# A token router whose statistics, gate matrix and first rows are made in the feed-forward ahead of it, and whose inverse list is built with other operands

**Trace summary.** One profiled execution on the slowest core, in us unless ns is written; L12 is line 12 of the kernel. 1 busy time (PEld: TensorE's weight loads), 2 busy tenths in 40 slices (PEclk: granted clock), 3 DMA queues, 4 the chain that ended last, 5 costly groups with the idle time before them and its releaser, 6 DMA issues. The chain is left out here.

```text
span 1294.5 us, 24361 instructions
## 1 busy us (share of the span) xinstructions
PE 1056.7 (82%) x9655; PEld 915.2 (71%) x9656; DVE 810.9 (63%) x1476; ACT 669.9 (52%) x1095; POOL 380.2 (29%) x319
## 2 busy tenths in 40 slices
PE   5979996997993896766899589677689959489996
PEld 4658886996992475655799447465579959389996
DVE  5695664548648549975654664997665566635554
ACT  5573632433422556884555255688455535455553
POOL 1000001004004418990100141799010021045553
PEclk9899997998996997997899799799899975689998
DMA  8040002000000000011000000001100049344441
GB/s 281 1 137 1 1 1 102 1 1 1 1 1 1 1 9 28 27 46 34 1 1 1 1 0 9 27 27 44 37 1 1 1 177 375 132 144 141 136 134 50
DMA packets 45658, 68.42 MB, mean 53 GB/s; under 512 B 5793, under 2 KB 37298, under 8 KB 45428
## 3 DMA queue, kind: packets, MB, share of 16 engines
q1 hardware_dynamic: 39224, 45.39, 10.3%
q0 software_dynamic: 4992, 19.54, 4.7%
q10 hardware_dynamic: 1344, 2.11, 0.4%
HBM read 46.02 MB, written 17.73 MB: 49 GB/s over the span
## 5 line engine op out<-in xcount | busy, mean ns | idle before, releaser
L1190 ACT COPY at_area<-at_work 128x512 f32<-128x512 f32 (+1 forms) x136 | 91.3, 710 | 91.7 <-PE at_work L1298 38.2
L52 DVE TENSOR_TENSOR ml_rT<-ml_r_in,ml_rT 128x512 fp32r<-128x512 f32 x64 | 44.2, 690 | 91.7 <-ACT ml_r_in L1611 91.5
L1610 ACT ACTIVATE ml_rT<-ml_f,cols 128x512 fp32r<-128x512 f32 x64 | 44.3, 693 | 86.0 <-PE ml_f L47 86.0
L2198 PE MATMUL moe_up<-moe_hsT,moe_w_up 128*128 128x128 f32 x624 | 77.6, 279 | 0.0
L2198 PEld LDWEIGHTS moe_up<-moe_hsT,moe_w_up 128*128 128x128 f32 x624 | 74.5, 195 | 0.1
L2212 PE MATMUL moe_dn<-moe_w,moe_aT 128*128 x312 | 73.8, 380 | 0.0
L1338 PE MATMUL at_work<-l_k_room,at_area 32*32 32x128 f32 x2048 | 48.1, 294 | 30.4 <-DVE l_t_room L1475 28.1
L45 PE MATMUL ml_f<-ml_w,ml_rT 128*128 128x256 f32 x256 | 72.5, 283 | 0.0
L47 PE MATMUL ml_f<-ml_w,ml_rT 128*128 128x256 f32 x256 | 72.4, 283 | 0.0
L46 PE MATMUL ml_f<-ml_w,ml_rT 128*128 128x256 f32 x256 | 72.4, 283 | 0.0
L1298 PE MATMUL at_work<-w_qk,at_area 128*128 128x512 f32 x128 | 62.9, 648 | 10.9 <-ACT at_area L1186 10.9
(11 more groups left out here) (326 smaller groups left out, 3331.1 us busy)
## 6 DMA issues: line engine op xcount, KB each, us to landing
moe_w<-in_moe_w SPq DMA_DIRECT2D x16, 512.0 KB, 9.8
row_dram<-X SPq DMA_DIRECT2D x16, 512.0 KB, 5.2
l_k_room<-at_area SPq DMA_DIRECT2D x128, 32.0 KB, 1.8
row_dram<-moe_hrow SPq DMA_DIRECT2D x8, 512.0 KB, 7.7
X<-in_x SPq DMA_DIRECT2D x6, 512.0 KB, 10.0
rows<-mod_rows_dram SPq DMA_DIRECT2D x1, 3072.0 KB, 11.1
w_ffn<-in_w_ffn SPq DMA_DIRECT2D x1, 2048.0 KB, 15.7
l_k_room<-in_w SPq DMA_DIRECT2D x2, 1024.0 KB, 4.9
```

The costliest lines, as they stand in the source:

```text
L1190: return act.copy(out, in_)
L1610: act.activation(rT[:, n % RING, 0, :], f1[:, n % 2, :], ACT.Relu, bias=c.cols[:, col:col + 1])
L2198: last = pe.matmul(up[:, j % 2, m, :], w_up[:, j % 2, k, m * P:(m + 1) * P], hsT[:, j % 2, k, :], start=(k == 0), stop=(k == KD - 1))
```

**Starting point.**

| what | value |
|---|---|
| median of 3 runs | 1291.0 us (1287.4 to 1291.22) |
| the profiled execution | 1296.28 us |
| its span in the trace | 1294.5 us, mean granted TensorE clock 0.905 |
| busy: PE, DVE, ACT, POOL | 1056.7, 810.9, 669.9, 380.2 us |
| last feed-forward product (PE) | ends at 1046.4 us |
| block of the router | 1050.9 to about 1130 us |
| tiles of the experts | from there to the end |

**Reference program.**

```python
# second feed-forward of the layer before (h2: 4096 x 256)
x = skip2 + relu(h2 @ W1.T + b1) @ W2.T + b2
# modulated layernorm, router, experts
h = layernorm(x) * (1 + scale) + shift
x_red = h @ w_red                                   # 256 -> 16
wg_n = wg / max(norm(wg, axis=1), 1e-4)             # 8 experts x 16
gates = softmax(x_red @ wg_n.T, axis=1)
scores, idx = max(gates, axis=1), argmax(gates, axis=1)
o = gelu(h @ W1[idx] + b1[idx]) @ W2[idx] + b2[idx]
out = x + gate * o * scores
```

**Modification.** The statistics (`router_look`, `router_root`, `router_shift`) of the first four groups, the norm of the gate and its folded matrix, the normalization of the first two groups, and the stores of `X` of seven groups are issued inside `mlp`. The norm's root is a power on GpSimd and no ScalarE root. The buffers for normalized rows are two rows of `rows1` that are free by then. The choice runs on groups 0 to 3 after the modulation of group 6, and on groups 4 to 7 at the end; the gates of the first three groups are written ahead of the second choice's end. In the inversion the one-hot of the rows is the stationary operand (four buffers, float32r), the moving one is the one-hot of the tiles times the token's number, which is kept in two parts (place in the tile, 1 to 128, and the rest, a multiple of 128) so that float32r holds each exactly; their sums are added behind it, and no transpose follows.

```diff
+def router_look(c, dve, q):
+    if q >= 1:
+        dve.wait_ge(c.shared("rt_seen"), q)
+    for t in range(TJ):
+        last = dve.bn_stats(c.rt_stats[:, t, :], c.X[:, q * TJ + t, :])
...
+    for t in range(TJ):
+        last = dve.bn_aggr(c.rt_mv[:, q % 4, t, :], c.rt_stats[:, t, :])
+    last.then_inc(c.shared("rt_seen"), 1)
+def router_root(c, pool, q):
...
+    pool.tensor_scalar(c.rt_ve[:], c.rt_mv[:, q % 4, :, 1], EPS, None, ALU.add).then_inc(c.shared("rt_eps"), 1)
+    pool.wait_ge(c.shared("rt_eps"), q + 1)
+    pool.tensor_tensor(c.rt_rs[:, q % 4], c.rt_ve[:], c.mhalf[:, 0:TJ], ALU.pow).then_inc(c.shared("rt_root"), 1)
+def router_shift(c, dve, q):
...
+def router_normalize(c, act, q):
+    act.wait_ge(c.shared("rt_shifted"), q + 1)
+    for t in range(TJ):
+        last = act.activation(c.rt_xhat[q % 2][:, t, :], c.X[:, q * TJ + t, :], ACT.Identity,
+                              bias=c.rt_shift[:, q % 4, t:t + 1], scale=c.rt_rs[:, q % 4, t:t + 1])
+    last.then_inc(c.shared("rt_normal"), 1)
...
 def mlp(c, h, own):
+        @block.sync
+        def _(sp):
+            if h == 1:
+                sp.dma_start(w_redT[:], d["w_redT"]).then_inc(g_loaded, 16)
+                sp.dma_start(wgT[:], d["wgT"]).then_inc(g_loaded, 16)
+                store_x(c, sp, B - 1)
+            for b in range(B - 1):
+                sp.wait_ge(x_done, h * 2 * B + 2 * b + 2)
+                store_x(c, sp, h * B + b)
...
         def _(act):
+            if h == 1:
+                for q in range(2):
+                    router_normalize(c, act, q)
...
         def _(pe):
+            def gate(m):
+                if m == 0:
...
+                    pe.matmul(tp[0:GR, 0, 0:E_], ones[:], wsq[:], start=True, stop=True).then_inc(norm_ready, 1)
+                if m == 6:
+                    pe.wait_ge(wg_ready, 1)
+                    for k in range(KD):
+                        last = pe.matmul(tp[:, 1, k * E_:(k + 1) * E_], w_redT[:, k * P:(k + 1) * P], wgT[:],
+                                         start=True, stop=True)
+                    last.then_inc(product_ready, 1)
...
         def _(dve):
+            def router(b, m):
+                if (b, m) in LOOK:     # [(0, 1), (0, 3), (1, 0), (1, 7)]
+                    router_look(c, dve, LOOK.index((b, m)))
+                if (b, m) in SHIFT:    # [(0, 7), (1, 1), (2, 0), (2, 4)]
+                    router_shift(c, dve, SHIFT.index((b, m)))
...
 def moe(c, out):
         def _(act):
+                    normalize(2)
...
                     for q in range(QS):
                         take_turned(q)
-                        if q + 2 < QS:
-                            normalize(q + 2)
+                        if q + 3 < QS:
+                            normalize(q + 3)
+                        if q == 5:
+                            exponentials(0)
+                        if q == 6:
+                            gates(0)
+                    gates(1)
+                    gates(2)
+                    exponentials(1)
+                    for q in range(3, QS):
+                        gates(q)
+                    act.wait_ge(one_hot, 1)
+                    act.wait_ge(const_ready, 3)
+                    act.activation(place_in_tile[:, :, 0, :], in_tile, ACT.Copy, scale=place[:, 0:1]
+                                   ).then_inc(place_ready, 1)
         def _(pe):
-                        last = pe.matmul(np_[0:NT, 0:P], in_tile[:, t, :], in_row[:, t // 8 % 2, t % 8, :],
+                        last = pe.matmul(np_[:, 0:2 * NT], in_row[:, t // 8, t % 8, :],
+                                         place_in_tile[:, t].rearrange("p a n -> p (a n)"),
                                          start=(t == 0), stop=(t == TILES - 1))
...
-                    pe.wait_ge(invs_ready, 1)
-                    pe.transpose(tp[:, 0, 0, 0:NT], invs[:], c.ident[0:NT, 0:NT]).then_inc(tokens_ready, 1)
         def _(dve):
                     for q in range(QS):
                         modulate(q)
+                        if B <= q + 3 < QS:
+                            router_shift(c, dve, q + 3)
+                        if q + 4 < QS:
+                            router_look(c, dve, q + 4)
+                        if q == 6:
+                            dve.wait_ge(const_ready, 3)
+                            dve.wait_ge(carry_ready, 2)
+                            choice(0)
+                    choice(1)
...
-                    dve.tensor_tensor(in_tile, in_tile, number[:].unsqueeze(2).broadcast_to([P, TILES, NT]),
-                                      ALU.mult).then_inc(in_tile_ready, 1)
+                    dve.tensor_tensor(place_in_tile[:, :, 1, :], in_tile, rest[:].unsqueeze(2).broadcast_to([P, TILES, NT]),
+                                      ALU.mult).then_inc(rest_ready, 1)
                     for n in range(4):
-                        if n >= 2:
-                            dve.wait_ge(in_row_used, n - 1)
-                        dve.tensor_tensor(in_row[:, n % 2], row_of[:, 8 * n:8 * n + 8].unsqueeze(2).broadcast_to([P, 8, P]),
+                        dve.tensor_tensor(in_row[:, n], row_of[:, 8 * n:8 * n + 8].unsqueeze(2).broadcast_to([P, 8, P]),
```

More of the change, by code:

```diff
@@ L126, in lasting, with dram_rows @@
     c.rows1 = c.sb("rows1", [P, B, 6, DM])
+    c.rt_stats = c.sb("rt_stats", [P, TJ, 6])
+    c.rt_mv = c.sb("rt_mv", [P, 4, TJ, 2])
+    c.rt_ve = c.sb("rt_ve", [P, TJ])
+    c.rt_rs = c.sb("rt_rs", [P, 4, TJ])
+    c.rt_shift = c.sb("rt_shift", [P, 4, TJ])
+    c.w_gate = c.sb("w_gate", [P, KD, E_])
+    c.rt_xhat = [c.rows1[:, :, n, :] for n in range(2)]
+    c.row_dram = c.nc.dram_tensor("row_dram", (TILES * P, 3 * DM), F32, kind="Internal").ap()
+QS = 2 * B
+def dram_rows(c, q, part):
+    h, b = q // B, q % B
+    at = b * S + h * TJ * P
+    return c.row_dram[at:at + TJ * P, part * DM:(part + 1) * DM].rearrange("(t p) n -> p t n", p=P)
@@ new lines, in store_x @@
+def store_x(c, sp, q):
+    sp.dma_start(dram_rows(c, q, 1), c.X[:, q * TJ:(q + 1) * TJ, :]).then_inc(c.shared(f"x_stored{q // B}"), 16)
+def router_look(c, dve, q):
[3 more added lines that the diff above has]
+        last = dve.bn_stats(c.rt_stats[:, t, :], c.X[:, q * TJ + t, :])
+    last.then_inc(c.shared("rt_looked"), 1)
+    dve.wait_ge(c.shared("rt_looked"), q + 1)
+    if q >= 4:
+        dve.wait_ge(c.shared("rt_shifted"), q - 3)
+    for t in range(TJ):
+        last = dve.bn_aggr(c.rt_mv[:, q % 4, t, :], c.rt_stats[:, t, :])
+    last.then_inc(c.shared("rt_seen"), 1)
@@ new lines, in router_root @@
+def router_root(c, pool, q):
+    pool.wait_ge(c.shared("rt_seen"), q + 1)
+    if q >= 1:
+        pool.wait_ge(c.shared("rt_root"), q)
+    if q >= 4:
+        pool.wait_ge(c.shared("rt_normal"), q - 3)
+    pool.tensor_scalar(c.rt_ve[:], c.rt_mv[:, q % 4, :, 1], EPS, None, ALU.add).then_inc(c.shared("rt_eps"), 1)
+    pool.wait_ge(c.shared("rt_eps"), q + 1)
+    pool.tensor_tensor(c.rt_rs[:, q % 4], c.rt_ve[:], c.mhalf[:, 0:TJ], ALU.pow).then_inc(c.shared("rt_root"), 1)
+def router_shift(c, dve, q):
+    dve.wait_ge(c.shared("rt_root"), q + 1)
+    if q >= 4:
+        dve.wait_ge(c.shared("rt_normal"), q - 3)
+    dve.scalar_tensor_tensor(c.rt_shift[:, q % 4], c.rt_mv[:, q % 4, :, 0], -1.0, c.rt_rs[:, q % 4], ALU.mult, ALU.mult
+                             ).then_inc(c.shared("rt_shifted"), 1)
@@ L1564, in mlp @@
     STEPS = B * MF
+    x_done = sem("x_done")
+    if h == 1:
+        w_redT = c.sb("w_redT", [GR, DM], ctx=own)
+        wgT, wsq = c.sb("wgT", [GR, E_], ctx=own), c.sb("wsq", [GR, E_], ctx=own)
+        ones = c.sb("ones", [GR, GR], ctx=own)
+        g_loaded, ones_ready, wsq_ready, norm_ready = sem("g_loaded"), sem("ones"), sem("wsq"), sem("norm")
+        clear_ready, inv_ready, wg_ready, product_ready = sem("clear"), sem("inv"), sem("wg"), sem("product")
     def nth(n):
@@ L1587, in _ @@
                 pool.tensor_tensor(rs[:, b % 2], ve[:], c.mhalf[:, 0:TJ], ALU.pow).then_inc(rstd_ready, 1)
+                if h == 1 and b == 2:
+                    for q in range(2):
+                        router_root(c, pool, q)
+            if h == 1:
+                pool.memset(ones[:], 1.0).then_inc(ones_ready, 1)
+                for q in range(2, B):
+                    router_root(c, pool, q)
+                pool.wait_ge(clear_ready, 1)
+                pool.tensor_tensor(wsq[:], wsq[:], c.mhalf[0:GR, 0:E_], ALU.pow).then_inc(inv_ready, 1)
         @block.scalar
@@ L1673, in _ @@
                         turn(b + 1)
+                    if h == 1 and b == B - 1:
+                        gate(m)
                 if n == LAG:
@@ L1721, in finish @@
                 dve.wait_ge(sum_order, h * 2 * B + i + 1)
-                dve.tensor_tensor(xs, xs, y, ALU.add)
+                dve.tensor_tensor(xs, xs, y, ALU.add).then_inc(x_done, 1)
+            def router(b, m):
[3 more added lines that the diff above has]
+                    router_shift(c, dve, SHIFT.index((b, m)))
```

(73 more changed lines are left out.)

150 lines of the change are left out of this document (37 added, 113 removed).

**Predicted.** TensorE, full at clock 0.50 between second feed-forward and expert tiles, was the bound, with a wait ahead of it. Terms -6 - 1.4 - 4 + 1.2, about -10 us, gave 1280.5 us, 8 times in 10 between 1274 and 1286.

**Outcome.** The kernel now needs 0.7% less time.

| | before | after |
|---|---|---|
| median, 20 runs each | 1291.59 us | 1282.33 us (1277.1 to 1288.12) |
| ratio to the kernel before | 1 | 0.993, 95% interval 0.9917 to 0.9944 |
| the profiled execution | 1296.28 us | 1281.78 us |
| its span, mean granted clock | 1294.5 us, 0.905 | 1279.7 us, 0.910 |
| busy: PE, DVE, ACT, POOL | 1056.7, 810.9, 669.9, 380.2 us | 1051.4, 809.9, 671.8, 389.4 us |

A ratio of 0.993 is 9.0 us less than 1291.6 us (7.2 to 10.7 by the interval). The two profiled spans differ by 14.8 us, more than the interval allows: the second feed-forward starts at 945.12 us in one trace and at 940.15 us in the other, and 4.15 of these 4.97 us are there already at the start of this layer's first feed-forward (623.25 and 619.10 us), behind code that the change leaves alone. So the stages are compared from their own starts.

What follows compares the result with a forecast made beforehand.

Steps and rivals of the forecast that it cites:

- the wait ahead of the router goes, 6 us: Between last feed-forward product and first modulation: first two groups' waits go, putting the last logits 6 us earlier.
- TensorE's full stretch: Router groups, TensorE full from 1062 to 1103 us: claimed to start only some 2.5 us earlier.
- the groups keep 5.0 us each: Eight groups of 512 tokens on TensorE: rhythm of 5.0 us per group, clock staying 0.50.
- the stores of X moved out of the crowded stretch give nothing: Seven of eight stores of X leave the crowded stretch; no gain, since they were not waited for last.
- the choice gives 1.4 us: Choosing after the last logits: 256 columns become 128, about 1.4 us less.
- placing: Placing and the last small steps were claimed to come out equal.
- the inversion gives 4 us: TensorE's 9.8 us of inversion, held by two row buffers; four buffers and 32 single products save some 4 us.
- the feed-forward gets 1.2 us longer: Work added inside the feed-forward: 0.7 us of gate products, 0.5 us showing from VectorE and ScalarE work.
- The way to slower: Added feed-forward work holds up TensorE, clock 1.00 to 0.50 for last 25 us: up to 15 us; slower 0.02.

**Why the prediction was right in its sum, and what it sized wrong.**

The main cause of the outcome (1282.33 us against 1291.59 us, ratio 0.993) is that the statistics and normalization of the first groups no longer stand between the last feed-forward product and the router's first modulation. That modulation started 10.71 us after the product before and 4.55 us after it now, and the last logits came 6.44 us earlier. With the statistics alone put back the last logits came at 57.47 us, not at 50.39 us, and the kernel took 1291.17 us, as much as before the change. Not all of that is the wait itself: 5.9 us are, 1.0 us came because the early half of the choice then held up the last group's modulation, and 1.6 us lie behind the first gather, where the granted clock rose later (below).

- *Forecast: the wait ahead of the router goes, 6 us.* Right: 6.44 us. One sentence on the way was wrong: it let TensorE's full stretch begin only about 2.5 us earlier. The second group's turn, with which that stretch begins, started 17.5 us after the last feed-forward product in the kernel before and 11.3 us after it in the changed one, 6.2 us earlier. The forecast named the statistics, root and normalization; the gate matrix also stood there. Put back alone it held the first modulation until 7.74 us and the logits until 53.65 us, but it is the shorter chain, and with the statistics in place it ran beneath them.
- *Forecast: the groups keep 5.0 us each at the granted clock 0.50.* Nearly: the clock was 0.50 throughout, but the gate products of four groups in a row began 5.14, 5.18 and 5.19 us apart, then 5.01. GpSimd's root had moved under VectorE's modulation and took 1.11 and 1.98 us where it mostly took 0.23 and 1.04 us, and VectorE waited for it. That costs 0.5 us (0.13 + 0.17 + 0.18) against the forecast. Against the kernel before it costs nothing, since there the first two of these starts were 5.69 us apart.
- *Forecast: the stores of X moved out of the crowded stretch give nothing.* Right: with all of them back the kernel took 1282.67 us, and up to the first gather no stage moved by more than 0.02 us, though the DMA share among the groups was 1.08.
- *Forecast: the choice gives 1.4 us.* The halves gave 1.18 us at this place. A larger part was not in the sum, which let placing come out equal without a word on ScalarE: the first groups' gates, written early, leave ScalarE free for the product that the new inversion asks of it. With one choice and all gates at the end, the inversion began 4.75 us later (1.7 us for the choice, 3.1 us waiting for ScalarE) and the kernel took 1290.71 us. Against the kernel before this is no gain, since there VectorE made that product; the change would have lost it without the early gates.
- *Forecast: the inversion gives 4 us, ending 1.5 us behind the last row one-hot.* This is the term that was mis-sized: it gave 2.77 us (9.79 to 7.02) and ended 3.8 us behind (1109.94 to 1113.70). The forecast took VectorE's rows (1.22 us for eight tiles) as the bound; it is TensorE, with eight products in 1.75 us. The old products ran their second half at the granted clock 1.00, which the forecast had not looked at, and the new ones stay at 0.50. At 0.50 the old and the new products start the same 0.213 us apart; what fell is their number, as the trace has two products for each float32 call (64) and one for each float32r call (32). Splitting each new one in two, which makes 64 again, took 13.8 us without a rise of the clock. So the 64 old products would have taken about 13.7 us (an estimate, 64 times 0.213) had their clock stayed down; its rise made that 9.79 us and left 2.77 us to gain. With the old inversion put back the kernel took 1286.46 us.
- *Forecast: the feed-forward gets 1.2 us longer.* 0.97 us, but with other parts: the forecast had 0.7 us for the gate's products (they took 1.02 us at 0.50 in the kernel before, which halved is 0.5 us at 1.00; they took 0.61 us) and 0.5 us for the work of VectorE and ScalarE. With the gate matrix out of it again the feed-forward took 101.20 us, against 101.25 us before, so all of that, 1.0 us and more than the products themselves, is the gate's part, and the statistics placed in it are free.
- *The way to slower (the clock falling in the feed-forward)* did not come: the granted clock stayed 1.00 up to the last product of the feed-forward.

6.4 + 1.2 + 2.8 - 1.0 is 9.4 us, with 0.4 us more behind the inversion 9.8; the medians give 9.3. The forecast of 1280.5 us was 1.8 us too low. Its terms add up to 10.2 us, which from its starting value of 1291.0 us gives 1280.8 and not 1280.5 us; the kernel before took 1291.59 us over 20 runs, 0.6 us more than that value; and the gain was 0.9 us short of 10.2 us. In that gain the inversion fell 1.2 us short and the choice 0.2, while the wait, the feed-forward and the stretch behind the inversion together gave 1.1 us more than forecast, and the medians show 0.6 us less than the traces. That the sum came out so near is in part errors cancelling.

What sets the 0.213 us of a product is inferred and not shown by a run of its own. At the granted clock 0.50 it is the spacing with 128 stationary columns whatever is moved: 8 columns (the gate products), 38 and 40, 78, or 128 (the router's transposes). One pair of products in the kernel before, with 16 stationary and 8 moved columns, came only 0.048 us apart, which speaks for the load of the stationary operand where few columns are moved. It can't be the whole rule: the old products of the inversion, with 39 stationary and 128 moved columns, came 0.213 us apart too. The Trainium skill, page "TensorE: Matmul & The Clock Gate", section "LDWEIGHTS (loading the stationary operand)", has the load's time go with its columns, which fits the equal price of 8 to 78 moved columns and the cheap pair, and not by itself the old products; its formula gives an estimate of 107 ns for 128 columns, half of the spacing measured here, and the measurement decides.

The span behind the first gather varies between 163.1 and 164.8 us over the eight traces, though no edit touches that stretch. It goes with the clock. In every trace TensorE has the granted clock 0.50 from the first gather on and then gets 1.00, which it keeps until 6 to 8 us before the end. For the changed kernel and for the one with the statistics back, the stretch from the first gather to that rise and the 9 us behind it:

```profile
core 0: us, PE busy (x) PEld busy (x) DVE busy (x) ACT busy (x) POOL busy (x), PEclk, DMA share, GB/s
1116.49:1125.40 8.91, 3.38 (x15) 3.01 (x16) 0.00 (x0) 3.98 (x5) 5.97 (x6) 0.50 0.71 223
1125.40:1134.40 9.00, 9.00 (x68) 8.49 (x68) 3.92 (x8) 4.89 (x8) 1.80 (x2) 1.00 0.16 59
```

```profile
1125.12:1137.32 12.20, 6.67 (x30) 6.30 (x31) 0.69 (x1) 4.87 (x7) 5.96 (x6) 0.50 0.58 193
1137.32:1146.32 9.00, 9.00 (x65) 8.44 (x64) 4.24 (x9) 5.14 (x7) 2.14 (x3) 1.00 0.15 38
```

| kernel | first gather to the rise of the clock | first gather to the end |
|---|---|---|
| the changed kernel | 8.9 | 163.2 |
| with the stores of X back in the router | 8.9 | 163.1 |
| with the old inversion | 9.9 | 163.5 |
| the kernel before | 10.0 | 163.7 |
| with the gate matrix back in the router | 10.4 | 163.9 |
| with the choice in one piece | 11.0 | 164.3 |
| with each product of the inversion in two | 12.1 | 164.8 |
| with the statistics back in the router | 12.2 | 164.8 |

A rise that comes 3.3 us later goes with a span 1.6 us longer. What sets the moment of the rise stays open, and whether a kernel has the same moment in all its runs does too, as each has one trace.

**What to carry to other kernels.**

At a hard boundary between two stages, list every chain that stands ahead of the first operation of the bounding loop and compare their lengths; moving the longest into idle slots of the stage before pays only down to the next one (here 6.4 us with both chains moved, 3.3 us of it lost again with the shorter put back, and that shorter chain costs the stage before 1.0 us). When products replace others, count them and price them at the clock they will get, and not at the rate of the operands' producer. And when work changes engines, look at what is queued there: the same inversion waited 3.1 us more for ScalarE when all 32 gates stood ahead of its product.

**What the runs showed of the hardware.**

TensorE full of work is not enough for the clock to rise. Float32 products of a 39-column stationary operand and 128 moved columns got from 0.50 to 1.00 after 5.4 us in the kernel before and after 5.2 us in the one with the old inversion. Float32r products with 78 moved columns (7.0 us) or 40 and 38 (13.8 us), and the router's transposes and 8-column products (39 us), stayed at 0.50 though TensorE was as busy.

GpSimd and VectorE get in each other's way for single operations. From the timeline of the changed kernel:

```profile
1061.44 1.19 DVE L2117 TENSOR_TENSOR moe_hrow<-rows 128x1024 f32<-128x1024 f32 x1
1061.61 1.11 POOL L177 TENSOR_SCALAR rt_ve<-rt_mv 128x4 f32<-128x4 f32 x1 [2.01 <-DVE rt_mv L166]
1062.66 1.22 DVE L2120 TENSOR_TENSOR moe_hrow<-moe_hrow,rows 128x1024 f32<-128x1024 f32 x1
1062.80 1.98 POOL L179 TENSOR_TENSOR rt_rs<-rt_ve,mhalf 128x4 f32<-128x4 f32 x1
```

and of the kernel before, at a place where VectorE ran no operation when they began:

```profile
1066.65 0.23 POOL L1881 TENSOR_SCALAR moe_ve<-moe_mv 128x4 f32<-128x4 f32 x1 [2.01 <-DVE moe_mv L2009]
1066.96 1.04 POOL L1883 TENSOR_TENSOR moe_rs<-moe_ve,mhalf 128x4 f32<-128x4 f32 x1
```

The same four elements per partition cost GpSimd 0.88 and 0.94 us more when VectorE had just started a sum or product of two tensors, and the first ends 0.1 us after VectorE's. Beside VectorE's statistics, which read one tensor, they cost no more than alone (0.23 and 1.04 us from 1052.80 us on in the kernel before, with the statistics running from 1052.75). The Trainium skill, page "SBUF — State Buffer", section "Terms", says that the two engines arbitrate for a shared port pair which is held for a full instruction while the loser blocks; the trace agrees where GpSimd comes second. Where VectorE came second, 0.02 us behind GpSimd (1066.98 us in the kernel before), it took 1.26 us against 1.19 to 1.23 us elsewhere, so no such wait shows.
